# Two attention layers on one core: the loop unrolled, each item's stages spread over four halves

## The edit

`attend` is written anew around a list of items; the loop is gone.

- `ITEMS` is the order of the 16 items: (0,0), (0,1), (0,2), (1,0), and then layer 0 of sequence b and layer 1 of sequence b - 2 in turn. Half k attends item k; there are halves -2 to 16, all straight code.
- The stages of an item k stand in four halves: norm, turn and projection in half k - 2; parts and restacking at units 1 to 3 of half k - 1; scores, exps and products in half k; the output projection at units 4 and 5 of half k + 1. The tail follows in half k + 2 at early places, or for the last three sequences in half k + 1 at late places.
- `xn` is gone. PE turns the layer's input itself; the factor of the rmsnorm (`rr1`) goes into ACT's copy of V and its square, and into the scaling of the heads, which becomes an instruction with two factors.
- High and low parts lie in one tile (`hl_q`, `hl_k`), and k is written by two DMAs instead of four. SP starts them when the low part is done.
- QS, KS and OT have two buffers by the parity of k (before by layer), V has three, Hs a ring of five sequences.
- The three PR banks are handed out in the order of use by a table (`bank_table`), with one pair of semaphores for each bank: filled and freed.
- In `score_unit` both pieces of a chunk make their scores first, then both add their masks.
- Score buffers and exp buffers alternate by a running chunk number.

The core of the diff, with what is left out marked. First the items and the places of the stages:

```diff
+ITEMS = ([(0, b) for b in range(3)] + [(1, 0)] + [(l, b - 2 * l) for b in range(3, B) for l in range(2)]
+         + [(1, B - 2), (1, B - 1)])
+HALVES = range(-2, NK + 1)
+HRING, VRING, NPR = 5, 3, 3
+PARTS_AT = (1, 2, 3)
+OUT_AT = (4, 5)
+NORM0_AT = (0, 1, 2, 3)
+NORM1_AT = (6, 7)
+TURN_AT = 7
+PROJECT_AT = (8, 9, 11, 12)
+QK_AT = (14, 15)
+TAIL_EARLY = dict(stats=(0, 1, 2, 3, 5), f_turn=(6, 7), logits=9, picks=10, ranks=13, slots=14)
+TAIL_LATE = dict(stats=(6, 7, 8, 9, 10), f_turn=(11, 12), logits=13, picks=13, ranks=15, slots=15)
+TAIL_IN = {2 * b + 5: b for b in range(5)} | {14: 5, 15: 6, 16: 7}
...
-            with eng.Fori(2, B - 1) as i:
-                half(att=(0, i), prep=(1, i - 1), wo=(1, i - 2), tail=None, prev=1)
-                half(att=(1, i - 1), prep=(0, i + 1), wo=(0, i), tail=i - 2, prev=0)
...
-        PLACES = [dict(norms=(1, 2), turn=3, project=(4, 5, 6, 7), norm=8, parts=10, out=(12, 14)),
-                  dict(norms=(0, 1), turn=3, project=(4, 5, 6, 7), norm=8, parts=10, out=(11, 14),
-                       stats=(2, 3, 4, 6, 6), f_turn=(10, 11), logits=12, ranks=14)]
```

SP's restacking:

```diff
+            def restack(k):
+                r = k % 2
...
+                for i, n in enumerate(PARTS):
+                    sp.wait_ge(hi_done, 3 * k + i + 1)
+                    sp.wait_ge(*freed(("parts", k, n)))
+                    if n < 2:
+                        for part in two:
+                            sp.dma_start(q_stack[r][n, part].rearrange("d h s -> h d s"), hl_q[:, n, part, :].bitcast(F32)
+                                         ).then_inc(unstacked[n], 16)
+                        continue
+                    for twin in range(2):
+                        sp.dma_start(k_stack[r][:, twin].rearrange("g d k s -> g d (k s)"),
+                                     hl_k[:, :, :].rearrange("p k s -> p (k s)").bitcast(F32)
+                                     ).then_inc(unstacked[n], 16)
+                if k >= 2:
+                    sp.wait_ge(exped, CHUNK0[k - 1])
+                sp.wait_ge(unstacked[2], UNSTACK[2] * (k + 1))
...
+            def half(k):
...
+                if 0 <= k + 1 < NK:
+                    restack(k + 1)
```

PE's scores, and its half:

```diff
                     for j in range(0, nh, per):
                         out = spread(sc[:, 512 * (j // per):512 * (j // per) + 1], [[w, per], [1, w]])
-                        q = QS[l][:, g // 2, (h0 + j) * S + kt * P:(h0 + j) * S + kt * P + 1]
-                        mm(out, KS[l][:, g, kt * P:(kt + 1) * P], spread(q, [[S, per], [1, w]]),
+                        q = QS[r][:, g // 2, (h0 + j) * S + kt * P:(h0 + j) * S + kt * P + 1]
+                        mm(out, KS[r][:, g, kt * P:(kt + 1) * P], spread(q, [[S, per], [1, w]]),
                            start=True, stop=False)
+                    for j in range(0, nh, per):
                         out = spread(sc[:, 512 * (j // per):512 * (j // per) + 1], [[w, per], [1, mw]])
                         last = mm(out, ident_b[:, :], spread(mask_b[l][:, 0:1], [[0, per], [1, mw]]),
                                   start=False, stop=True)
...
+            def half(k):
+                tail, at = tail_in(k), tail_places(k)
                 for u in range(UNITS):
...
+                    if 0 <= k < NK:
+                        score_unit(k, u)
                         if u > 0:
+                            pv_unit(k, u - 1)
+                    if 0 <= k + 1 < NK and u in PARTS_AT:
+                        parts(k + 1, PARTS[PARTS_AT.index(u)])
+                    if 0 <= k - 1 < NK and u in OUT_AT:
+                        project_out(k - 1, OUT_AT.index(u))
+                    if k + 2 < NK and u == TURN_AT:
+                        for f in range(DH):
+                            turn(k + 2, f)
+                    if k + 2 < NK and u in PROJECT_AT:
+                        project(k + 2, PROJECT_AT.index(u))
```

ACT: the values, and its half, where it waits for DVE in the order of the units:

```diff
+            def values(k, t):
...
+                nc.scalar.activation(VA[k % VRING][:, t, :, 0:HD], pr[:, NQK:NPROJ].rearrange("p (g d) -> p g d", g=KVH),
+                                     ACT.Copy, scale=scale)
...
+            def half(k):
...
+                        exp_unit(k, u)
+                    if 0 <= k + 1 < NK and u in PARTS_AT:
+                        split_parts(k + 1, PARTS_AT.index(u), PARTS[PARTS_AT.index(u)])
...
+                        if l == 0 and u == NORM0_AT[3]:
+                            rsqrt(r, lnv[:, :], vv[:, :], eps_rms[:, :], 1.0,
+                                  var_ready[0], 2 * b + 2, ln_done[0], 2 * b + 2, rstd_ready[0])
...
                     if tail is not None:
                         if u in (at["stats"][1], at["stats"][3]):
                             n = int(u == at["stats"][3])
                             rsqrt(rr2[:, :], lnv2[:, :], mv2[:, :, 1], eps_ln[:, :], 1.0,
                                   var2_ready, 2 * tail + n + 1, ln2_done, 2 * tail + n + 1, rstd2_ready)
```

DVE's half:

```diff
+            def half(k):
...
+                    if 0 <= k < NK and u % TT == 0 and u > 0:
+                        normalise(k, u // TT - 1)
+                    if 0 <= k + 1 < NK and u in PARTS_AT:
+                        low_part(k + 1, PARTS_AT.index(u), PARTS[PARTS_AT.index(u)])
+                    if 0 <= k - 1 < NK and u in OUT_AT:
+                        residual(k - 1, OUT_AT.index(u))
...
                     if tail is not None:
                         if u == at["stats"][0]:
+                            tail_1(tail)
                         if u == at["stats"][2]:
+                            tail_2(tail)
                         if u == at["stats"][4]:
+                            tail_3(tail)
...
```

More of the change, by code:

```diff
@@ L626, in project_out, with turn @@
                                   WO[l][:, m, :], start=(m == 0), stop=(m == KVH // 2 - 1))
-                last.then_inc(wo_done[l], 1)
-            def half(att, prep, wo, tail, prev):
-                at = places(att)
+                done(last, key)
+            def turn(k, f):
+                l, b = ITEMS[k]
+                key = ("turn", k, f)
+                if l == 0:
+                    pe.wait_ge(h_ready, b + 1)
+                else:
+                    for u in two:
+                        pe.wait_ge(*freed(("wo", ITEM[(0, b)], u)))
+                pr = open_bank(pe, key)
+                for t in range(TT):
+                    last = tr(pr[:, t * P:(t + 1) * P], Hs[:, b % HRING, t, f * P:(f + 1) * P], ident)
+                done(last, key)
@@ new lines, in project, with turn_f @@
+            def project(k, t):
+                l, key = ITEMS[k][0], ("project", k, t)
+                for f in range(DH):
+                    pe.wait_ge(*freed(("turn", k, f)))
+                pr = open_bank(pe, key)
+                for f in range(DH):
+                    last = mm(pr[:, 0:NPROJ], xT[:, f, t * P:(t + 1) * P], W[l][:, f, :],
+                              start=(f == 0), stop=(f == DH - 1))
+                done(last, key)
+            def turn_f(b, f):
+                key = ("turn_f", b, f)
+                pe.wait_ge(f_ready, b + 1)
+                pr = open_bank(pe, key)
+                for t in range(TT):
+                    last = tr(pr[:, t * P:(t + 1) * P], Ff[:, t, f * P:(f + 1) * P], ident)
+                done(last, key)
@@ L717, in _ @@
+                        if u == at["ranks"]:
+                            ranks(tail)
+                if 0 <= k < NK:
+                    pv_unit(k, UNITS - 1)
+            for k in HALVES:
+                half(k)
         @block.scalar
@@ L818, in _, with stats @@
             last.then_inc(setup_v, 1)
-            NORM = [6, 4]
-            def norm_stats(l, b, s):
+            ns = Steps(dve, norm_v, 1 << 20, 0)
+            ts = Steps(dve, tail_v, 1 << 20, 0)
+            def stats(src, s, mid, out):
+                for t in range(TT):
+                    last = v.bn_stats(mid[:, t, :], src[:, t, :])
+                s.did(last)
+                s.settle()
+                for t in range(TT):
+                    last = v.bn_aggr(out[:, t, :], mid[:, t, :])
+                return last
@@ L1058, in half @@
-                        if u == at["logits"]:
-                            tail_5(tail, ts)
-                    if wo is not None and u in at["out"]:
-                        residual(*wo, at["out"].index(u))
-                    if tail is not None and u == at["ranks"]:
-                        tail_6(tail, ts)
-                        ts.end()
-                if att is not None:
-                    normalise(la, a, KVH - 1)
-            def finish(l, b):
-                for u in range(2):
-                    residual(l, b, u)
@@ L1072, in _ @@
-            dve.sem_inc(f_ready, 1)
-            program(dve, half, finish)
+                            tail_4(tail)
+                        if u == at["picks"]:
+                            tail_5(tail)
+                        if u == at["slots"]:
+                            tail_6(tail)
```

(4 more changed lines are left out.)

846 lines of the change are left out of this document (368 added, 478 removed).

## The computation

```
x  = hidden (8 x 512 x 256)
a  = layernorm(x)
a  = a + global_attn(rmsnorm(a))     # 16 heads of 16, 4 key heads, causal; K and V by way of a latent of 64
a  = a + local_attn(rmsnorm(a))      # the same heads, causal, window of 64 keys
x  = x + layernorm(a)
f  = layernorm(x)
gate logits = f @ gate (256 x 8); the two best of 8 experts, softmax over the two
x  = x + layernorm(sum of weight * expert(f))     # silu(f @ w1) * (f @ w3) @ w2, inner width 1024
per attention: q, k are turned by rope, then each head is scaled to unit mean square; softmax(q k / 4 + mask) v; output matrix
```

## Where the time went without the edit

| | us |
|---|---|
| median of three runs | 1640.24 |
| the profiled execution | 1636.32 |
| its span, from the first to the last instruction | 1634.5 |
| attention, from the first score to the last product with V | 816 |
| PE busy in the whole span | 1306.4 |
| VectorE | 904.3 |
| ScalarE | 593.1 |

### Profiler output for the unedited kernel

How to read it: one execution, slowest core, us unless ns; L and a number is a source line. 1 busy time by engine, 2 the same in 40 slices (tenths; PEclk the granted TensorE clock), 3 DMA queues, 4 the chain that set the end, 5 groups by cost and what they waited for, 6 DMA issues and landing times. The chain is left out here.

```text
span 1634.5 us, 31622 instructions
## 1 busy us (share of the span) xinstructions
PE 1306.4 (80%) x9675; PEld 997.7 (61%) x9707; DVE 904.3 (55%) x2534; ACT 593.1 (36%) x1174; POOL 215.3 (13%) x222
## 2 busy tenths in 40 slices
PE   3577877687777967788785399999999999999940
PEld 2243433444434534354443399999999999999940
DVE  5234435546346364474655566657666675757536
ACT  1245443354343633445332223223323232323227
POOL 2000000200202102002021100011011011101004
PEclk9689988897888988898988599999999999999975
DMA  2442235523444245422543813030313213021026
GB/s 64 109 116 77 67 77 123 148 75 68 128 115 117 64 101 141 114 79 68 127 143 104 260 39 104 27 116 26 103 35 106 69 60 115 26 90 51 28 107 215
DMA packets 97566, 155.32 MB, mean 95 GB/s; under 512 B 9568, under 2 KB 68448, under 8 KB 93408
## 3 DMA queue, kind: packets, MB, share of 16 engines
q1 hardware_dynamic: 86752, 132.49, 29.7%
q0 software_dynamic: 6528, 17.90, 3.3%
q10 hardware_dynamic: 4224, 4.19, 0.8%
HBM read 99.93 MB, written 54.62 MB: 95 GB/s over the span
## 5 line engine op out<-in xcount | busy, mean ns | idle before, releaser
L589 PE MATMUL SC<-QS,KS 128*128 128x384 f32 (+1 forms) x576 | 274.1, 539 | 147.8 <-DMA QS<-q_stack 145.7
L731 ACT ACTIVATE probs<-SC 128x768 f32<-128x768 f32 (+1 forms) x320 | 260.7, 830 | 362.0 <-PE SC L592 359.2
L1267 PE MATMUL HB<-hx,hi 128*128 128x256 f32 x1152 | 327.7, 284 | 2.8 <-DVE lx L1383 2.8
L1267 PE MATMUL HB<-lx,hi 128*128 128x256 f32 x1152 | 324.2, 281 | 0.0
L1267 PE MATMUL HB<-hx,lo 128*128 128x256 f32 x1152 | 323.2, 281 | 0.0
L589 PEld LDWEIGHTS SC<-QS,KS 128*128 128x128 f32 x576 | 127.6, 222 | 216.3 <-issue 168.1
L1352 ACT ACTIVATE gate_s<-HB 128x256 f32<-128x256 f32 x288 | 108.0, 382 | 363.7 <-PE HB L1267 358.4
L1267 PEld LDWEIGHTS HB<-hx,hi 128*128 128x128 f32 x1152 | 218.3, 190 | 3.2 <-DVE lo L1369 3.2
L1267 PEld LDWEIGHTS HB<-hx,lo 128*128 128x128 f32 x1152 | 218.4, 190 | 0.0
L1267 PEld LDWEIGHTS HB<-lx,hi 128*128 128x128 f32 x1152 | 217.7, 189 | 0.0
L1413 DVE TENSOR_TENSOR prod<-gate_s,HB 128x256 f32<-128x256 f32 x288 | 120.8, 420 | 165.4 <-ACT gate_s L1352 125.4
(11 more groups left out here) (168 smaller groups left out, 1674.9 us busy)
## 6 DMA issues: line engine op xcount, KB each, us to landing
QS<-q_stack SPq DMA_DIRECT2D x64, 512.0 KB, 9.8
raw_w<-in_w SPq DMA_DIRECT2D x96, 256.0 KB, 3.3
xg<-xs SPq DMA_DIRECT2D x38, 258.0 KB, 2.6
q_stack<-hi_q SPq DMA_DIRECT2D x32, 256.0 KB
q_stack<-lo_q SPq DMA_DIRECT2D x32, 256.0 KB
KS<-k_stack SPq DMA_DIRECT2D x32, 256.0 KB, 7.5
got<-ys SPq DMA_DIRECT2D x8, 1024.0 KB, 7.7
Xin<-in_x SPq DMA_DIRECT2D x8, 512.0 KB, 13.5
```

The costliest lines, as they stand in the source:

```text
L589: mm(out, KS[l][:, g, kt * P:(kt + 1) * P], spread(q, [[S, per], [1, w]]), start=True, stop=False)
L731: nc.scalar.activation(spread(probs[:, n % 4, 0:1], [[512, nb], [1, cols]]), spread(SC[n % 2][:, 0:1], [[512, nb], [1, cols]]), ACT.Exp, s ...
L1267: last = mm(out, w[:, a, c], x[:, s, a, :], start=(a == 0 and p == 0), stop=(a == DH - 1 and p == 2))
```

## Forecast, written ahead of the run

PE was taken to bound the halves and the restacking DMA the time between them. Attention falls from 816 to 645 us, 171 less; with 2 off at the start and 1.5 added at the end, 1636.3 becomes 1465 us, range 1425 to 1510.

## On the chip

Change in run time: -12.3%.

The changed kernel takes 1438.8 us (median of four runs, 1436.82 to 1444.5); the kernel before, run beside it, 1641.86 (1634.86 to 1647.51). The ratio is 0.8771, 95% interval 0.8727 to 0.8814. The forecast was 1465 with 1425 to 1510 as its own range. The profiled execution took 1444.5 us, span 1442.7.

The account below looks back on a forecast made before the run.

Parts of the forecast that it names:

- margin of "8 us or more": Restacking chain in each half: scores' inputs ready at 29 us in a half of 37 to 41 us.
- The rsqrt wait of layer-0 halves: In six layer-0 halves that prepare a layer-0 item, the rms rsqrt waits for `layer_norm_h`, 1.2 us each.
- The lengths without a wait: Halves at full clock without waits: layer 0 40.9 us, layer 1 with a tail 36.7, without one 35.4.
- The slow start of the first half: The first layer-0 half still starts at the low clock, adding 3.3 us.
- The wait in the halves with a tail: PE waits for unit 4's exp, queued behind the rsqrt and `tail_2`: 5.0 us with low clock, 6.5 in the last two.
- The mask order: Scores of both pieces before both masks: half the possible gain, 1.0 us per layer-0 half, 0.6 per layer-1 half.
- The copy: Dropping the normalised copy saves four VectorE instructions a half; worth nothing, as VectorE has idle time.
- Start and end: Outside the attention's steady halves: first scores some 2 us sooner, the end 1.5 us later.
- rival C: ScalarE and VectorE never catch PE: no such waits (-48) and full mask gain (-13), 1405 us; chance 0.08.
- A: The restack still ends last between halves; with half the old wait left 100 us come back, 1565 us; chance 0.13.
- B: PE's clock in the attention still swings although the long waits are gone: 51 us more, 1515 us; chance 0.08.
- D: Straight code of ten halves arrives late, stopping PE 13 us in each: 37 us lost, 1675 us; chance 0.03.

Follow-up runs that it names:

- GATE at ten units: Changed kernel with SP's restacking of each item held until the exps of ten units of the item before are done; 1599.17 us, ratio 0.9741.
- The split: Changed kernel with `tail_2` of the five early tails cut in two, the statistics of Xres moved behind the normalisation; 1429.03 us, ratio 0.8699.
- loop written straight: Kernel before with its loop of five rounds written out as straight code, nothing else changed; 1643.07 us, ratio 0.9998.
- the run with the later rsqrt: Changed kernel with the second rsqrt of the five early tails at unit 4 on ScalarE instead of unit 3; 1441.07 us, ratio 0.8767.
- the run with the copy: Changed kernel with four VectorE operations per item writing a copy as large as `xn` that nothing reads; 1457.41 us, ratio 0.8872.

## Afterwards

### Why the prediction was right, and where not

**Right in the mechanism.** The waits for QS go, the clock rises with them (0.97 over the attention, above the 0.93 asked for), and PE is the bound inside the halves. The restacking with GATE at ten units shows that this is 157 us and not something that came along. The chain was worked out as ready at 29 us; the second QS transfer landed 29.5 us into the layer-0 half and 27.6 into the one with a tail. But the margin of "8 us or more" was not kept in six of the fifteen halves. It is 5.0 us in two layer-1 halves that are shorter than the 37 to 41 the text counted with (32.3 and 36.0 us), and 6.4 to 7.3 in the layer-0 halves from 291 us on, where the second QS transfer landed only 32 to 33 us into the half; the reason stays open.

**The sum, term by term.** Attention was forecast at 645 and took 623.4.

| term | forecast | measured |
|---|---|---|
| first layer-0 half | 44.4 | 41.3 |
| five layer-0 halves that prepare layer 0 | 41.1 | 39.3 |
| two others | 39.9 | 39.3 |
| layer-1 half without tail | 34.8 | 32.3 |
| five halves with early tail | 41.1 | 40.8 |
| last two halves | 37.5 | 35.3 |

- *The rsqrt wait of layer-0 halves* (1.2 us, six times) did not happen: halves that prepare a layer-0 item and the one at 532.06 that prepares none take the same 39.33 us. That step failed: ScalarE does wait in order, but only 0.57 us, and PE does not feel it. It is 7.2 of the 21.6 us. The row, of ScalarE's timeline in the half from 211.33, kernel after:

```profile
221.47 0.30 ACT L745 ACTIVATE lnv<-vv,eps_rms 128x4 f32<-128x4 f32 x1 [0.57 <-DVE vv L875]
```

- *The lengths without a wait* were too long because the windows of before still held small waits that I left in. From 167.0 to 203.5 PE is busy for 32.91 of 36.50 us, and the forecast took off only the low clock. In the same kind of half after, PE is busy for 30.96 of 32.29. That is 2.5 us there and the nearest explanation for the 2.2 in the last two halves; it was not tested by itself. The wait in those two was sized about right: PE waits 4.7 and 4.3 us there, with 6.8 and 3.4 us at the lower level, which at 0.38 makes 7.2 and 5.6 for the 6.5 forecast. For the 0.6 us that layer-0 halves are shorter as well, no row shows a reason.
- *The slow start of the first half* was kept at 3.3 us and measured 2.0 (41.33 against 39.33).
- *The wait in the halves with a tail* was foreseen in its place (`tail_2` from 7 to 11.9 us, in the trace 7.3 to 11.9) and mis-sized twice. The split shows such a half at 37.97 to 38.18 without that wait, so wait and clock cost some 2.8 us, not 5.0, and the half itself is some 1.9 us longer than the 36.1 (36.7 - 0.6) worked out. The two errors cancel to 0.3, which is luck. Some 0.4 of the 1.9 is a misread row: the wait of 3.5 us for `turned` that was taken off holds an opening product which the trace of before does not record; with the loop written straight the same wait is 3.1. And its path was half right: the text let it go over ScalarE's queue, and the run with the later rsqrt shows that VectorE's `turned` would hold PE as long.
- *The mask order*: half of the 26 us was taken, 13; measured 9.6, of which some 8 are its own. Nearly all of it lies in layer 0, as the bound "where ScalarE limits it" allows: in layer 1 it is hidden.
- *The copy* at nothing: right for the attention.
- *Start and end.* The 2 us at the start did not come: first scores at 59.06 against 58.37. The first k_stack write stands at 36.06, no sooner than the 36.10 of before, and from it to the scores the chain of DMAs takes 23.0 us. The end was put at 1.5 later and came 1.3 sooner (51.18 against 52.50 us).
- *Slips in the working*: the seven ScalarE waits add up to 38.0 us (45.2 with the six rsqrts), not to the 48 of rival C. With 38 C stands at 1414, not 1405, and that is also the lower end that the stated bounds give, not 1425. The time at which PE wants the exp of unit 4 adds up to 9.9 us, not 9.7. In the earlier trace rows the first slice holds a 3, and the clock has single slices of 6 and 7. None of them decides anything here.

**The rivals.** A falls: no wait for QS is left, and the run gated at unit 10 shows what A would have looked like. B, the clock swinging with short waits, falls as forecast: the clock is 1.00 throughout from 77.6 to 265.4 us. But that stretch tests it little: from 80 to 261 us PE waited only ten times, 4.1 us in all and 0.8 at most. Of the swings that the Trainium skill ("TensorE: Matmul & The Clock Gate", section on psum-queue depth-cycling) describes, no run here shows one. The smallest wait behind which the clock fell inside the attention is one of 1.3 us in the first half (at 73.00, lower level from 74.22 to 77.63), and in the run with `tail_2` split the same wait had no fall behind it; every other fall there comes behind a longer one. D falls with the loop written straight. C (no wait in the tails, full gain of the masks) was the nearest of them in time but not in cause: those waits are there.

**What stays open.** The gated run keeps 41 of the 193 us of the attention (816.0 to 775.2). The mask order is some 10 of it and the second half without projection 5; the other 26 were not taken apart by a run. The windows show where they lie: beside the run with the straight loop (819.0 us, PE busy 650.9) the gated run (775.2, 616.6) has 34 us less busy time and 10 us less idle time of PE.

### What to carry to other kernels

When a DMA chain ends last at a boundary, move its start up by more than the wait that it leaves, and work out the margin in the shortest stage, not the usual one; here the clock came back with it (0.86 to 0.97). An engine that works in order holds whoever waits for the things behind a long step: look for that behind the engine that the wait names, since a wait's name is only the signal that came last. And compare stage by stage: a total can move by 1% in a part that nobody touched.

### What was not expected of the hardware

- 64 more VectorE instructions in straight code slowed a loop hundreds of us later by 15.4 to 17 us of its 760, as packets of q14 went from 44 to 90; 128 and 256 more did nothing. Without the two counts beside it the run with the copy would have read as "the copy costs 16 us".
- A wait of PE of 2.2 to 2.3 us is followed by 3.4 us at the lower level of the clock in some halves and not in others of the same form and with the same wait: in the changed kernel run again the half from 250.22 shows 2.23 us of waiting and a mean clock of 1.00, the one from 408.97 2.25 us and 0.96. It costs 1.1 to 1.6 us a half (40.6 to 41.1 against 39.5).
